# Attention scores of one head as 64-row TensorE matmuls on two row tiles, with three high/low products instead of four

**Profile.** The page is one execution under the profiler, slowest core; times in us unless marked ns, Lnnn a source line. Parts: engine busy times, 40 slices in busy tenths (PEclk is TensorE's granted clock), DMA queues, the critical chain, the costliest instruction groups (busy, mean ns, idle before and its releaser), DMA issues.

```text
span 3045.6 us, 54491 instructions
## 1 busy us (share of the span) xinstructions
PE 2964.4 (97%) x13824; PEld 1813.2 (60%) x13824; DVE 2249.3 (74%) x3444; ACT 1923.3 (63%) x3397; POOL 1397.6 (46%) x1790
## 2 busy tenths in 40 slices
PE   7999999999999999999999999999999999999966
PEld 5555555666666666666666666666666666555555
DVE  5555567777777777777777777777777777777767
ACT  3666666666666666666666666666666666666631
POOL 2333344454454444444444444444444444454434
PEclk9999999999999999999999999999999999999987
DMA  5333333333333333333333333333333333323211
GB/s 159 85 88 86 93 99 94 99 93 93 100 93 93 98 93 92 99 93 91 100 93 90 101 93 89 101 94 88 95 102 87 103 94 85 89 77 90 80 59 41
DMA packets 240583, 281.09 MB, mean 92 GB/s; under 512 B 18704, under 2 KB 174480, under 8 KB 240272
## 3 DMA queue, kind: packets, MB, share of 16 engines
q1 hardware_dynamic: 164752, 238.50, 27.8%
q10 hardware_dynamic: 75776, 41.95, 4.6%
HBM read 104.21 MB, written 75.50 MB: 59 GB/s over the span
## 4 chain that ended last, share of the span: by engine, by line
PE 89%; DVE 4%; issue 2%; DMA 2%; POOL 2%; ACT 1%; SPq 0%; POOLq 0%; DVEq 0%; ACTq 0%
PE side L940 30%; PE context L989 29%; PE score L979 29%; DVE neg_max L756 1%; DMA q_st<-q_lo 1%; POOL q_lo L411 1%; PE context L940 1%; DVE mix L790 1%; DVE mix L795 1%; PE side L1008 0%; PE side L947 0%; DMA v_scr<-c_out 0%; DVE gate L811 0%; ACT qk_f L575 0%; DVE stats L719 0%
## 5 line engine op out<-in xcount | busy, mean ns | idle before, releaser
L591 ACT ACTIVATE e_ring<-score,neg_max 128x1024 f32<-128x1024 f32 x1024 | 1132.8, 1111 | 640.2 <-DVE neg_max L756 610.6
L756 DVE TENSOR_REDUCE neg_max<-score 128x1 f32<-128x1024 f32 x1024 | 1205.2, 1219 | 311.0 <-PE score L979 304.9
L989 PE MATMUL context<-e_ring,v_scaled 128*64 128x512 f32 x4096 | 991.8, 605 | 4.7 <-POOL v_scaled L455 4.2
L979 PE MATMUL score<-q_st,k_st 128*128 128x512 f32 x2048 | 820.5, 401 | 11.1 <-DMA q_st<-q_lo 5.7
L979 PE MATMUL score<-q_st,k_sw 128*128 128x512 f32 x2048 | 802.9, 392 | 0.0
L455 POOL TENSOR_TENSOR v_scaled<-v_pair,e_inv 128x128 f32<-128x128 f32 x512 | 205.4, 401 | 932.9 <-DVE e_inv L761 855.1
L989 PEld LDWEIGHTS context<-e_ring,v_scaled 128*64 128x64 f32 x4096 | 248.3, 136 | 479.5 <-issue 453.8
L411 POOL TENSOR_TENSOR q_lo<-qk_f,q_st 64x512 fp32r<-64x512 f32 x256 | 327.8, 1281 | 353.9 <-ACT q_st L583 331.1
L979 PEld LDWEIGHTS score<-q_st,k_st 128*128 128x128 f32 x2048 | 385.7, 188 | 108.7 <-ACT e_ring L591 33.8
L979 PEld LDWEIGHTS score<-q_st,k_sw 128*128 128x128 f32 x2048 | 386.2, 189 | 68.3
L411 POOL TENSOR_TENSOR k_sw<-qk_f,k_st 64x512 fp32r<-64x512 f32 x256 | 326.5, 1275 | 115.1 <-ACT k_st L583 91.0
(11 more groups left out here) (149 smaller groups left out, 3848.7 us busy)
## 6 DMA issues: line engine op xcount, KB each, us to landing
k_st<-k_sw SPq DMA_DIRECT2D x256, 128.0 KB, 2.3
k_sw<-k_st SPq DMA_DIRECT2D x256, 128.0 KB, 2.4
q_st<-q_lo SPq DMA_DIRECT2D x128, 256.0 KB, 2.8
v_pair<-v_scr SPq DMA_DIRECT2D x64, 512.0 KB, 3.8
c_scr<-c_out ACTq DMA_DIRECT2D x64, 512.0 KB, 3.2
c_in<-c_scr SPq DMA_DIRECT2D x64, 512.0 KB, 3.6
v_scr<-v_out SPq DMA_DIRECT2D x60, 512.0 KB, 3.2
w_raw<-in_wqk SPq DMA_DIRECT2D x64, 256.0 KB, 2.7
```

Of the source, the lines that this page charges most:

```text
L591: act.activation(e_ring[:, (2 * kt + h) % 4, :], score[h][:, :], ACT.Exp, bias=neg_max[:, kt % 2, h:h + 1], accum_out=e_sum[:, kt % 2, h:h ...
L756: dve.reduce_max(neg_max[:, kt % 2, h:h + 1], score[h][:, :], AX.X, negate=True).then_inc(max_done, 1)
L979: mm = pe.matmul(score[h][:, halves(c)], k[:, par, h, bass.ts(kt, P)], q_st[:, par, h, halves(c)], start=k is k_st, stop=k is k_sw)
L989: mm = pe.matmul(context[head_rows(h), halves(c)], v_scaled[:, kt % 2, head_rows(h)], e_ring[:, (2 * kt + h) % 4, halves(c)], start=kt == ...
```

**Old kernel.**

| what | value |
|---|---|
| time, median of 3 runs (lowest to highest) | 3043.95 us (3043.5 to 3047.2) |
| span of the profiled execution | 3045.6 us |
| PE busy, matmuls | 2964.4 us (97%), 13824 |
| DVE busy | 2249.3 us (74%) |
| ACT busy | 1923.3 us (63%) |
| POOL busy | 1397.6 us (46%) |
| from 1400 to 2400 us: PE, DVE, ACT, POOL busy | 1000.00, 776.17, 650.63, 475.74 us |
| from 1400 to 2400 us: granted TensorE clock, DMA share | 1.00, 0.33 |
| chain that ended last: PE | 89% |
| of it: side products L940, context L989, scores L979 | 30%, 29%, 29% |

**Computes.**

```python
def attn(x, ...):                                   # x is a layernormed input
    q = jnp.einsum('bsd,hpd->bhsp', x, q_w) + q_b
    k = jnp.einsum('bsd,hpd->bhsp', x, k_w) + k_b
    v = jnp.einsum('bsd,hpd->bhsp', x, v_w) + v_b
    scores = jnp.einsum('bhqp,bhkp->bhqk', q, k) / jnp.sqrt(jnp.float32(P))   # P = 64
    attn = jax.nn.softmax(scores, axis=2)
    ctx = jnp.einsum('bhqk,bhkp->bqhp', attn, v)
    return ctx.reshape(...) @ l_w.T + l_b
x = x + layernorm(attn(layernorm(x), ...))
x = x + layernorm(ffn(layernorm(x), W_r, W_k, W_v, mu_r, mu_k))   # a gated feed-forward with a token shift
```

**Patch.** Each head's scores are now made by six matmuls of 64 rows instead of four of 128 rows, in three products (high x high, low queries x high keys, high queries x low keys). In each product the two matmuls stand on rows 0 to 63 and 64 to 127 of the array, one for each half of the queries, and write different PSUM banks. The query projection takes its weight columns in swapped head order for the second half of the queries, so queries come out in the partitions where they are needed; keys are held once as computed (k_hi, k_lo) and once with the partition halves exchanged by DMA (kx_hi, kx_lo). The high and low parts are each made by one instruction on 128 partitions instead of two on 64. The weight tile is 320 columns instead of 256.

```diff
--- before.py
+++ after.py
+    W_COLS = 2 * P + Dh
+    W_Q = (slice(0, P), slice(Dh, Dh + P))
+    W_K = slice(Dh + P, W_COLS)
...
-        q_st = sb("q_st", [P, 2, 2, S], F32R)
-        k_st = sb("k_st", [P, 2, 2, S], F32R)
-        k_sw = sb("k_sw", [P, 2, 2, S], F32R)
+        q_hi, q_lo = sb("q_hi", [P, 2, 2, HALF], F32R), sb("q_lo", [P, 2, 2, HALF], F32R)
+        k_hi, k_lo = sb("k_hi", [P, 2, S], F32R), sb("k_lo", [P, 2, S], F32R)
+        kx_hi, kx_lo = sb("kx_hi", [P, 2, S], F32R), sb("kx_lo", [P, 2, S], F32R)
...
-        q_lo = sb("q_lo", [P, S], F32R)
...
-        w_raw = sb("w_raw", [P, DC, 2 * P])
-        w_hi, w_lo = sb("w_hi", [P, DC, 2 * P], F32R), sb("w_lo", [P, DC, 2 * P], F32R)
+        w_raw = sb("w_raw", [P, DC, W_COLS])
+        w_hi, w_lo = sb("w_hi", [P, DC, W_COLS], F32R), sb("w_lo", [P, DC, W_COLS], F32R)
...
+        BIAS_ROW = (1, 0, 2, 1)
...
+            sp.dma_start(qk_bias[0:Dh, 2, :], bqk[Dh:P, 0, :]).then_inc(bias_dma, 16)
+            sp.dma_start(qk_bias[Dh:P, 2, :], bqk[0:Dh, 0, :]).then_inc(bias_dma, 16)
...
-                sp.dma_start(w_raw[:, :, :], wqk[pair]).then_inc(w_raw_dma, 16)
+                sp.dma_start(w_raw[:, :, 0:P], wqk[pair][:, :, 0:P]).then_inc(w_raw_dma, 16)
+                sp.dma_start(w_raw[:, :, P:P + Dh], wqk[pair][:, :, 0:Dh]).then_inc(w_raw_dma, 16)
+                sp.dma_start(w_raw[:, :, W_K], wqk[pair][:, :, P:2 * P]).then_inc(w_raw_dma, 16)
...
-            def move_q(n, par):
-                sp.wait_ge(lo_first, n * 4 + 3)
-                sp.sem_inc(sp_passed, 1)
-                sp.dma_start(q_st[Dh:P, par, 0, :].bitcast(F32), q_lo[0:Dh, :].bitcast(F32)).then_inc(q_dma, 16)
-                sp.wait_ge(lo_done, lo_at(n, 2))
-                sp.sem_inc(sp_passed, 1)
-                sp.dma_start(q_st[0:Dh, par, 1, :].bitcast(F32), q_lo[Dh:P, :].bitcast(F32)).then_inc(q_dma, 16)
-
             def move_k(n, par, c):
                 sp.wait_ge(lo_done, lo_at(n, QK.index(("k", c))))
                 sp.sem_inc(sp_passed, 1)
-                for dst, src in ((k_st, k_sw), (k_sw, k_st)):
-                    sp.dma_start(dst[Dh:P, par, 0, halves(c)].bitcast(F32),
-                                 src[0:Dh, par, 0, halves(c)].bitcast(F32)).then_inc(k_dma[c], 16)
-                    sp.dma_start(dst[0:Dh, par, 1, halves(c)].bitcast(F32),
-                                 src[Dh:P, par, 1, halves(c)].bitcast(F32)).then_inc(k_dma[c], 16)
+                for dst, src in ((kx_hi, k_hi), (kx_lo, k_lo)):
+                    sp.dma_start(dst[Dh:P, par, halves(c)].bitcast(F32),
+                                 src[0:Dh, par, halves(c)].bitcast(F32)).then_inc(k_dma[c], 16)
+                    sp.dma_start(dst[0:Dh, par, halves(c)].bitcast(F32),
+                                 src[Dh:P, par, halves(c)].bitcast(F32)).then_inc(k_dma[c], 16)
...
-                    move_q(s.i + 1, 1 - s.par)
...
-                if u == 1:
-                    pool.wait_ge(q_dma, n * 32 + 32)
-                    pool.sem_inc(pool_passed, 1)
-                for h, done in enumerate((lo_first, lo_done)):
-                    rows = head_rows(h)
-                    if kind == "q":
-                        low(q_lo[rows, halves(c)], qk_f[rows, u % 2, :],
-                            q_st[rows, par, h, halves(c)]).then_inc(done, 1)
-                    else:
-                        low(k_sw[rows, par, h, halves(c)], qk_f[rows, u % 2, :],
-                            k_st[rows, par, h, halves(c)]).then_inc(done, 1)
-
-                    pool.wait_ge(done, n * 4 + (u + 1) if h == 0 else lo_at(n, u))
-                    pool.sem_inc(pool_passed, 1)
+                if kind == "q":
+                    low(q_lo[:, par, c, :], qk_f[:, u % 2, :], q_hi[:, par, c, :]).then_inc(lo_done, 1)
+                else:
+                    low(k_lo[:, par, halves(c)], qk_f[:, u % 2, :], k_hi[:, par, halves(c)]).then_inc(lo_done, 1)
...
-                               bias=qk_bias[:, "qk".index(QK[u][0]), bass.ds(pair, 1)],
+                               bias=qk_bias[:, BIAS_ROW[u], bass.ds(pair, 1)],
...
             def high_qk(n, par, u):
                 kind, c = QK[u]
                 act.wait_ge(f_done, f_at(n, u))
-                for h in range(2):
-                    last = act.activation((q_st if kind == "q" else k_st)[head_rows(h), par, h, halves(c)],
-                                          qk_f[head_rows(h), u % 2, :], ACT.Copy)
-                last.then_inc(hi_done, 1)
+                act.activation(q_hi[:, par, c, :] if kind == "q" else k_hi[:, par, halves(c)],
+                               qk_f[:, u % 2, :], ACT.Copy).then_inc(hi_done, 1)
...
-                w = slice(0, P) if kind == "q" else slice(P, 2 * P)
+                w = W_Q[half] if kind == "q" else W_K
...
             def scores(i, par, kt):
                 if kt == 0:
-                    pe.wait_ge(q_dma, i * 32 + 64)
+                    pe.wait_ge(lo_done, lo_at(i, 2))
                     pe.wait_ge(k_dma[0], i * 64 + 64)
                 if kt == KT // 2:
                     pe.wait_ge(k_dma[1], i * 64 + 64)
+                keys = bass.ts(kt, P)
                 for h in range(2):
                     pe.wait_ge(exp_done, i * 16 + (kt * 2 + h + 1))
-                    for c in range(2):
-                        for k in (k_st, k_sw):
-                            mm = pe.matmul(score[h][:, halves(c)], k[:, par, h, bass.ts(kt, P)],
-                                           q_st[:, par, h, halves(c)], start=k is k_st, stop=k is k_sw)
+                    for term, (k, kx, q) in enumerate(((k_hi, kx_hi, q_hi), (k_hi, kx_hi, q_lo), (k_lo, kx_lo, q_hi))):
+                        for r in range(2):
+                            c = r ^ h
+                            mm = pe.matmul(score[h][:, halves(c)], (k if r == h else kx)[head_rows(r), par, keys],
+                                           q[head_rows(r), par, c, :], start=term == 0, stop=term == 2)
                     mm.then_inc(scores_done, 1)
```

More of the change, by code:

```diff
@@ L87, in attention_ffn_block @@
         ident = sb("ident", [P, P])
-        qk_bias = sb("qk_bias", [P, 2, PAIRS + 1])
+        qk_bias = sb("qk_bias", [P, 3, PAIRS + 1])
         mu_sb = sb("mu_sb", [P, 2, DC])
@@ L127, in attention_ffn_block @@
             "exp_done f_done hi_done w_hi_done xt_done y_step ff_step c_out_done")
-        v_scaled_done, lo_first, lo_done, w_lo_done, c_lo_done, ka_lo_done, mix_lo_done = sems(
-            "v_scaled_done lo_first lo_done w_lo_done c_lo_done ka_lo_done mix_lo_done")
+        v_scaled_done, lo_done, w_lo_done, c_lo_done, ka_lo_done, mix_lo_done = sems(
+            "v_scaled_done lo_done w_lo_done c_lo_done ka_lo_done mix_lo_done")
         rstd_in, rstd_att, rstd_x1, rstd_ff = sems("rstd_in rstd_att rstd_x1 rstd_ff")
-        x_in_dma, w_raw_dma, x_res_dma, c_in_dma, v_pair_dma, v_out_dma, q_dma = sems(
-            "x_in_dma w_raw_dma x_res_dma c_in_dma v_pair_dma v_out_dma q_dma")
+        x_in_dma, w_raw_dma, x_res_dma, c_in_dma, v_pair_dma, v_out_dma = sems(
+            "x_in_dma w_raw_dma x_res_dma c_in_dma v_pair_dma v_out_dma")
         k_dma = sems("k_dma0 k_dma1")
@@ L150, in attention_ffn_block @@
             "pool": ((v_scaled_done, 8), (lo_done, 2), (w_lo_done, 1), (c_lo_done, 1), (ka_lo_done, 1)),
-            "sp": ((v_out_dma, 16), (q_dma, 32), (c_out_dma, 16), (out_dma, 16)),
+            "sp": ((v_out_dma, 16), (c_out_dma, 16), (out_dma, 16)),
         }
@@ L287, in _ @@
             sp.dma_start(v_bias[:, :], vb.partition_broadcast(P)).then_inc(bias_dma, 16)
-            sp.dma_start(qk_bias[:, :, :], bqk).then_inc(bias_dma, 16)
+            sp.dma_start(qk_bias[:, 0:2, :], bqk).then_inc(bias_dma, 16)
+            sp.dma_start(qk_bias[0:Dh, 2, :], bqk[Dh:P, 0, :]).then_inc(bias_dma, 16)
+            sp.dma_start(qk_bias[Dh:P, 2, :], bqk[0:Dh, 0, :]).then_inc(bias_dma, 16)
             sp.dma_start(l_bias[:, :], lb.partition_broadcast(P)).then_inc(bias_dma, 16)
@@ L354, in first_tiles @@
                         move_k(0, 0, 0)
-                    if t == 4:
-                        move_q(0, 0)
                 for d in first_v_dma:
@@ L553, in _ @@
                 act.sem_inc(s, n)
-            act.wait_ge(bias_dma, 64)
+            act.wait_ge(bias_dma, 96)
             act.activation(qk_bias[:, 0, :], qk_bias[:, 0, :], ACT.Copy, scale=Dh ** -0.5).then_inc(bias_ready, 1)
-            act.wait_ge(bias_ready, 1)
+            act.activation(qk_bias[:, 2, :], qk_bias[:, 2, :], ACT.Copy, scale=Dh ** -0.5).then_inc(bias_ready, 1)
+            act.wait_ge(bias_ready, 2)
             def high_w(n):
-                act.wait_ge(w_raw_dma, n * 16 + 16)
+                act.wait_ge(w_raw_dma, n * 48 + 48)
                 act.wait_ge(qk_done, qk_at(n - 1, 3))
@@ L845, in first_tiles @@
                 low(wv_lo[:, :, :], e_ring[:, 0:2, :], wv_hi[:, :, :]).then_inc(wv_split, 1)
-                dve.wait_ge(bias_dma, 64)
```

(1 more changed line is left out.)

**After the run.** The edit saved 3.7% of the run time.

The changed kernel takes 2932.36 us (2930.61 to 2934.24, 4 runs) against 3043.72 us, a ratio of 0.963 with a 95% interval of 0.9616 to 0.9643: 111.4 us or 3.7% faster.

The account below looks back on a forecast made before the run. The prediction took TensorE to bound the kernel: 243 us saved on score matmuls, less 50 us for tile-shape changes and 30 us for waits on VectorE, gives 160 us net and 2885 us, range 2810 to 2990 us.

Parts of the forecast that it names:

- Score time saved: Score matmuls on TensorE: eight at 1.90 us become six paired times at 1.42 us, saving 0.47 us a step, 243 us.
- the row tiles overlap: Score matmuls: two 64-row matmuls run side by side; if not, 0.95 us more a step and about 3,580 us.
- starting twelve matmuls is no limit: Score matmul starts: a narrow matmul with its weight load passes in 0.11 us, so twelve make 1.3 us.
- Price of the tile shape: One further change of tile shape on TensorE in each step: about 0.1 us more, 50 us over 512 steps.
- Waits on VectorE: TensorE waits at the one score buffer during VectorE's two maxima of 1219 ns a step and other work: 30 us.
- Off-path work: ScalarE and GpSimd lose half of their splitting and the wait on moved queries goes; both off the path, no gain counted.
- The theory that VectorE's chain alone had come to set the pace: From the experiments, about the changed kernel: halving the maximum would take at least 80 us off, under 2850 us.

**Why the prediction was right on the direction and range, and 47 us too hopeful.**

The main cause of the gain is that pairs of 64-row matmuls on the two row tiles (rows 0 to 63 and 64 to 127 of the array) run side by side, so that three products take the time of three matmuls where four products took four. The pairs start within 0.01 us of each other and follow at 0.23 us, the pace of single 128-row matmuls before. With four 128-row matmuls for each head put back, and all else as changed, the kernel took 3035.5 us, 10.7 us less than the kernel before the change: nearly all of the 111.4 us is the score matmuls. The Trainium skill, on the page TensorE: Matmul & The Clock Gate (Part 3, "The mechanism"), says that matmuls on different row groups start about 4 ns apart and overlap; this trace agrees.

The prediction had three terms: 243 us saved by two fewer score times in each of 512 steps, 50 us lost to one more change of tile shape in each step, and 30 us lost to waits on VectorE, 160 us net and 2885 us. The runs give each term, as differences from the kernel before in their own series (3043.72 us for the change, 3046.22 us for the other four). The kernels with 128-row matmuls mix the two heads of a pair and leave out some of the products, so they show times only. With four 128-row matmuls a head the gain is 10.7 us; with three and a halved maximum, which leaves TensorE neither the shape change nor the waits, it is 239.5 us; with the 64-row pairs and the halved maximum 150.2 us; the change itself has 111.4 us.

- **Score time saved: right.** 239.5 - 10.7 = 228.8 us, forecast 243. The idea that the row tiles overlap was taken from the column tiles of the context matmuls, and it held. The forecast that starting twelve matmuls is no limit held too.
- **Price of the tile shape: the step that was mis-sized.** 239.5 - 150.2 = 89.3 us, or 0.174 us for each of 512 steps, where the forecast had 0.1 us. It had read 0.32 us at the entry to the context matmuls and 0.34 us behind the first side product after them, instead of 0.23 within a shape, and counted one such excess for the added change. The added change has both: the first score starts 0.21 us after the last side product instead of 0.10 to 0.12 us in the steps read, and the second pair 0.34 us behind the first. In the 40 middle slots of eight steps each the price is 43.59 - 42.03 = 1.56 us a slot, 0.195 us a step. It is less in the first eight slots, where 24 of the 64 steps have no side work, so that the scores follow context work and no change is added. The Trainium skill states on the page TensorEngine Tiling (Array Packing), under "Key Properties", that changing the tiling mode drains TensorE; the gap of 0.21 us is in line with that. The first weight loads also start together with their matmuls at the entry; whether the price is all drain or partly the late loads was not separated.
- **Waits on VectorE: near in size, mostly in another place.** 150.2 - 111.4 = 38.8 us, forecast 30; the times of the two kernels themselves differ by 36.4 us, as the two series have the kernel before 2.5 us apart. The waits were expected at the score buffers. Most are ahead of the context matmuls: from the last score matmul of a step to its first context matmul it is 194.6 us over the kernel, and 171.9 with the halved maximum (added up from the starts in the traces). Some are at the score buffers in the first eight slots: from the scores of one head to those of the other 20.0 us against 14.8. VectorE's order has other work ahead of the reciprocal of the sums in two steps of each slot, 3.6 us of token mixing in one and a residual with its layernorm in the other, so GpSimd's scaled values come late. Without the first and last eight slots, the context matmuls of these two steps start 0.61 and 0.44 us behind the scores on average, and 0.32 in the other steps. A shorter maximum lets that work start earlier; taking the reciprocal ahead of it was not tried.
- **Off-path work: nearly right.** Half the splitting on ScalarE and GpSimd and the dropped moves of queries were counted as nothing; together with the rest of the layout they gave the 10.7 us, of which 5.7 us are the waits of the scores on moved queries.

The sum is 10.7 + 228.8 - 89.3 - 38.8 = 111.4 us; it closes because its terms are differences of the same four times. It takes for granted that the halved maximum would give nothing where eight full matmuls fill TensorE; in that run TensorE was busy for all of the 1000 us from 1400 to 2400, so there is no wait to take away in that stretch.

Neither of the two losses alone shows what the other is worth. Without the shape change the kernel gained 39 us more (150.7 us in all), without the long maximum 39 us more (150.2 us), and without both 128 us more (239.5 us). Taking out the shape change alone gives only 39 of its 89 us, as TensorE then waits on VectorE's chain: the waits of the context matmuls for the scaled values rose from 21.8 to 59.2 us. The theory that VectorE's chain alone had come to set the pace falls with the halved maximum, which gave 39 us and not the 80 us it asked for, and left TensorE busy for all of the 1000 us from 1400 to 2400. The Trainium skill has, on the page TensorEngine Tiling (Array Packing), under "PSUM Bottleneck", that tiling makes TensorE faster but not the reading of PSUM; here the maxima, which read the scores from PSUM, take 1217 ns where they took 1219 before, and halving them made the kernel 36 to 39 us faster.

**What to carry to other kernels.**

Two matmuls with half of the rows each, on two row tiles and into two PSUM banks, took the time of one here, so a contraction of 64 rows need not be stacked to fill the array. Count every entry into another tile shape as a price of its own, read from both sides of the first matmul (here 0.174 us, 89 us in all), and group work of one shape together. When TensorE is full and another engine has a quarter of its time left, look at the order of the other engine and not only at its sum: here short reciprocals stood behind long side jobs, and the waits went when the work ahead of them was shortened. That a new order alone would do it is not shown.

**What the runs showed of the hardware that was not expected.**

The first weight loads of a new tile shape did not run ahead of their matmuls: they start in the same 0.01 us (1501.59 at the entry to the scores, 1503.18 at the entry to context work, 1505.04 for the side product of 1505.05), where loads within the side products start 0.11 us ahead. After the entry to the scores, two loads of 64 rows start within 0.01 us of each other (1501.70 us) while a pair is running, and the pairs keep a pace of 0.23 us.
